# Experts of a node-block pair begin two eighths of a turn later, with norm and routing moved accordingly

**Trace summary.** One profiled execution on the slowest core, in us unless ns is written; L12 is line 12 of the kernel. 1 busy time (PEld: TensorE's weight loads), 2 busy tenths in 40 slices (PEclk: granted clock), 3 DMA queues, 4 the chain that ended last, 5 costly groups with the idle time before them and its releaser, 6 DMA issues.

```text
span 796.8 us, 14328 instructions
## 1 busy us (share of the span) xinstructions
PE 602.8 (76%) x4699; PEld 482.0 (60%) x4699; DVE 552.4 (69%) x1522; ACT 332.8 (42%) x679; POOL 463.5 (58%) x465
## 2 busy tenths in 40 slices
PE   3586757751658787888888778887878798888785
PEld 2221645640325676876777666776767687777673
DVE  8899969684444576765767576774757776776564
ACT  1692424434002434443524435353344445354564
POOL 5430488885777775765766666757557576672000
PEclk9665779885565998989999999989999999999997
DMA  9700011110333332333233222333233333231000
GB/s 258 219 1 1 20 44 46 39 40 20 101 107 101 98 103 81 95 88 88 86 94 86 87 84 84 93 94 87 73 87 93 86 95 95 85 101 40 14 1 17
DMA packets 45856, 62.36 MB, mean 78 GB/s; under 512 B 19771, under 2 KB 34728, under 8 KB 45800
## 3 DMA queue, kind: packets, MB, share of 16 engines
q0 software_dynamic: 18352, 46.26, 20.1%
q1 hardware_dynamic: 25634, 15.25, 6.8%
q10 hardware_dynamic: 1814, 0.20, 0.2%
HBM read 53.79 MB, written 7.89 MB: 77 GB/s over the span
## 4 chain that ended last, share of the span: by engine, by line
PE 33%; DVE 25%; issue 15%; POOL 11%; ACT 10%; DMA 4%; DVEq 1%; SPq 0%; ACTq 0%; POOLq 0%
PE ph L1498 11%; PE pagg L1425 10%; POOL rec_scratch L618 9%; DVE wide L1083 4%; PE py L1515 4%; ACT xt L1302 3%; DVE posf L814 3%; ACT xt L1297 3%; DMA stage<-h_scratch,gidx 3%; PE pagg L1437 2%; POOL stage L643 2%; ACT L1283 2%; DVE stage L969 2%; PE pmisc L1331 1%; PE pmisc L1472 1%
## 5 line engine op out<-in xcount | busy, mean ns | idle before, releaser
L643 POOL DMA_INDIRECT stage<-h_scratch,gidx x342 | 354.2, 1036 | 182.3 <-PE pagg L1425 90.0
L1297 ACT ACTIVATE xt<-ph,b1T,fac 128x256 f32<-128x256 f32 (+1 forms) x208 | 103.5, 547 | 197.0 <-PE ph L1498 196.7
L1425 PE MATMUL pagg<-stage 128*128 128x256 f16 x1026 | 162.7, 311 | 18.6 <-DMA stage<-h_scratch,gidx 17.5
L1071 DVE SCALAR_TENSOR_TENSOR xt<-xt,fac 128x512 f16<-128x512 f32 (+1 forms) x104 | 74.5, 716 | 128.7 <-ACT xt L1302 127.4
L1515 PE MATMUL py<-w1s,xt 128*128 128x256 f16 (+1 forms) x1200 | 151.8, 277 | 9.7 <-DVE xt L1071 9.4
L1498 PE MATMUL ph<-xt,w1p 128*128 128x256 f16 (+1 forms) x1248 | 156.2, 278 | 0.0
L1425 PEld LDWEIGHTS pagg<-stage 128*128 128x128 f16 x1026 | 118.2, 121 | 48.0 <-issue 22.8
L1515 PEld LDWEIGHTS py<-w1s,xt 128*128 128x128 f16 (+1 forms) x1200 | 118.1, 100 | 27.3 <-issue 8.5
L1498 PEld LDWEIGHTS ph<-xt,w1p 128*128 128x128 f16 x1248 | 122.8, 103 | 19.3 <-issue 1.4
L618 POOL DMA_INDIRECT rec_scratch<-cellrow,placeof x56 | 80.3, 1434 | 61.0 <-ACT cellrow L1212 44.2
L1083 DVE SCALAR_TENSOR_TENSOR wide<-py,comb,wide 128x256 f32<-128x256 f32 (+1 forms) x200 | 87.5, 477 | 3.6 <-PE py L1515 0.8
(11 more groups left out here) (275 smaller groups left out, 708.4 us busy)
## 6 DMA issues: line engine op xcount, KB each, us to landing
stage<-h_scratch,gidx POOLq DMA_INDIRECT x342, 2.8
xt<-in_x SPq DMA_DIRECT2D x1, 3072.0 KB
h_scratch<-hs SPq DMA_DIRECT2D x24, 128.0 KB, 1.7
out<-wide SPq DMA_DIRECT2D x12, 256.0 KB, 2.2
w1s<-in_L_ffn_w SPq DMA_DIRECT2D x1, 2048.0 KB, 12.8
w2s<-in_L_ffn_w SPq DMA_DIRECT2D x1, 2048.0 KB, 10.5
rec_scratch<-w1p POOLq DMA_DIRECT2D x1, 929.0 KB, 10.4
rec_scratch<-cellrow,placeof POOLq DMA_INDIRECT x56
```

The lines of the kernel that those rows point to most:

```text
L643: pool.indirect_dma_start(G[:, c, :, :].rearrange("p s d -> p (s d)"), None, h_dram[:, :], bass.IndirectOffsetOnAxis(ap=gidx[:, q, c:c + 1 ...
L1071: v.scalar_tensor_tensor(hp[:, e % 2, 1, :, 0:n], hT[:, e % 2, :, 0:n], fac[:, 5:6], hp[:, e % 2, 0, :, 0:n], ALU.mult, ALU.subtract).then ...
L1297: ins = a.activation(hT[:, e % 2, m, 0:n], ph[e % 2][:, m * 2 * P:m * 2 * P + n], ACT.Gelu, bias=b1T[:, e * KC + m:e * KC + m + 1], scale= ...
L1425: ins = t.matmul(psum, lhsT=weights[s], rhs=rows[:, r, :], start=(first and n == 0), stop=(last and n == len(PARTS) - 1))
```

**Old kernel.**

| | before |
|---|---|
| median of 3 runs | 796.95 us (795.67 to 798.19) |
| profiled execution | 798.52 us, span 796.8 us |
| PE busy | 602.8 us (76%) |
| DVE busy | 552.4 us (69%) |
| POOL busy | 463.5 us (58%) |
| ACT busy | 332.8 us (42%) |
| chain that ended last, by engine | PE 33%, DVE 25%, issue 15%, POOL 11%, ACT 10% |
| stretch 511.8 to 559.7 us (one turn) | PE busy 38.31, DVE 31.47, POOL 29.84, ACT 19.74 us; PE clock 0.93 |

**Reference program.**

```python
h = layernorm(x) @ gnn_w
x = x + segment_sum(edge_weight[:, None] * h[dst], src, 3125) + gnn_b      # 50000 edges
tok = layernorm(x)
p = softmax(tok @ router_w.T)                # 8 experts
rw, re = top_k(p, 2);  rw = rw / rw.sum(-1)
y = tok
for e in range(8):
    g = gelu(tok @ w1[e] + b1[e])
    y = y + combine[:, e:e+1] * (g @ w2[e] + b2[e])
x = x + y
```

**Patch.**

`UP`, `DOWN` and `ADD`, the steps at which a pair's first expert has its first product, its second product and its addition, go from 3, 4, 5 to 5, 6, 7. Transposing the tokens and the router's logits go from step 2 to step 4; the steps of the norm go to steps 1, 2 and 3, the choice of experts from step 4 to step 6, and the transposed weights and the bias into the next turn. On VectorE the step's selections, the statistics, the Newton steps, the norm, the probabilities and the combination now stand ahead of `low_hidden`, which waits for ScalarE's high half; before, they stood behind it.

```diff
--- before.py
+++ after.py
@@ -380,7 +380,7 @@
 
         def added(e):
 
-            return e if e < 3 else e + 1
+            return e if e < 4 else e + 1
 
         def apart(eng):
 
@@ -406,7 +406,7 @@
             turn(NT + 1, (NT + 1) % 2, False, False, True)
 
 
-        UP, DOWN, ADD = 3, 4, 5
+        UP, DOWN, ADD = 5, 6, 7
 
         def table(h):
 
@@ -1054,7 +1054,7 @@
 
                 n = len(blocks(t))
                 dve.wait_ge(s_yb, t + 1)
-                dve.wait_ge(s_yacc, (NE + 1) * t + 3)
+                dve.wait_ge(s_yacc, (NE + 1) * t + 4)
                 v.scalar_tensor_tensor(acc[:, q, 0:n, :], ptr[:, 0:n * D].rearrange("p (a d) -> p a d", a=n), fac[:, 10:11], acc[:, q, 0:n, :],
                                        ALU.mult, ALU.add).then_inc(s_yacc, 1)
 
@@ -1136,39 +1136,39 @@
                         take_sum(t * 2 - 1, 1, t - 1)
                     if s == 4 and agg:
                         take_sum(t * 2, 0, t)
-                    select_next()
-                    u, e, old = hidden_at(s, DOWN, t)
-                    if mid if old else exp:
-                        low_hidden(u, e)
                     if s == 3 and ahead:
                         rest_of_hot(t * 2 + 1, 1)
                     if s == 7 and ahead:
                         rest_of_hot(t * 2 + 2, 0)
-                    if mid and s == 0:
+                    select_next()
+                    if mid and s == 1:
                         statistics(t - 1)
+                    if mid and s == 2:
+                        newton(1)
                     if mid and s == 3:
+                        newton(2)
+                        apply_norm(t - 1)
+                    if mid and s == 6:
+                        probabilities(t - 1)
+                        combine(t - 1, 1 - q)
+                    while now[1] < len(todo) and todo[now[1]][0] <= s:
+                        select_next()
+                    u, e, old = hidden_at(s, DOWN, t)
+                    if mid if old else exp:
+                        low_hidden(u, e)
+                    if mid and s == 3:
+                        residual(t - 1, 1 - q)
+                    if mid and s == 5:
                         top_logit(t - 1)
-                        residual(t - 1, 1 - q)
-                    if mid and s == 4:
-                        probabilities(t - 1)
-                    if mid and s == 6:
-                        low_weights(t - 1)
+                    if exp and s == 1:
+                        low_weights(t - 2)
+                    if exp and s == 3:
+                        add_bias(t - 2, q)
                     u, e, old = hidden_at(s, ADD, t)
                     if mid if old else exp:
                         add_expert(u, q if not old else 1 - q, e)
-                    if mid and s == 7:
-                        add_bias(t - 1, 1 - q)
-                    if mid and s == 0:
-                        newton(1)
-                    if mid and s == 1:
-                        newton(2)
-                        apply_norm(t - 1)
-                    if mid and s == 2:
+                    if mid and s == 4:
                         low_tokens(t - 1, 1 - q)
-                    if mid and s == 4:
-                        combine(t - 1, 1 - q)
-                    while now[1] < len(todo) and todo[now[1]][0] <= s:
-                        select_next()
             turns(dve, turn)
 
         @block.scalar
@@ -1304,20 +1304,20 @@
             def turn(t, q, agg, mid, exp):
                 ahead = agg and not last_pair(t)
                 for s in range(NE):
-                    if mid and s == 2:
+                    if mid and s == 4:
                         copy_tokens(t - 1, 1 - q)
-                    if mid and s == 3:
+                    if mid and s == 5:
                         copy_logits(t - 1)
                     if ahead and s == 2:
                         round_hot(t * 2 + 1, 1)
                     if ahead and s == 6:
                         round_hot(t * 2 + 2, 0)
-                    if mid and s == 5:
-                        copy_weights(t - 1)
+                    if exp and s == 0:
+                        copy_weights(t - 2)
                     u, e, old = hidden_at(s, UP, t)
                     if mid if old else exp:
                         hidden(u, e)
-                    if mid and s == 3:
+                    if mid and s == 5:
                         exponentials(t - 1)
             turns(act, turn)
 
@@ -1457,7 +1457,7 @@
 
             def transpose_tokens(t):
                 pe.wait_ge(s_x2, t + 1)
-                wait(pe, s_yacc, (NE + 1) * (t - 1) + 4)
+                wait(pe, s_yacc, (NE + 1) * (t - 1) + 5)
                 for i in blocks(t):
                     for c in range(KC):
                         ins = t_.transpose(ptr[:, c * 2 * P + i * P:c * 2 * P + (i + 1) * P], x2[:, i, c * P:(c + 1) * P], ident[:, :])
@@ -1530,12 +1530,12 @@
             def turn(t, q, agg, mid, exp):
                 ahead = agg and not last_pair(t)
                 for s in range(NE):
-                    if mid and s == 2:
+                    if mid and s == 4:
                         transpose_tokens(t - 1)
-                    if mid and s == 5:
-                        transpose_weights(t - 1, 1 - q)
-                    if mid and s == 6:
-                        bias(t - 1)
+                    if exp and s == 0:
+                        transpose_weights(t - 2, q)
+                    if exp and s == 2:
+                        bias(t - 2)
                     if agg and s < 4:
                         aggregate(t * 2, 0, s)
                     elif ahead:
```

**Estimate beforehand.** TensorE, busy about 80% of a turn with holes waiting for VectorE, was taken to set the pace. Gaining 9 - 6 = 3 us per turn, 33 us over eleven, less about 5 us fill and drain, gave 769 us (748 to 796).

**Outcome.** Faster: a run takes 5.2% less time than it did.

The kernel after takes 755.11 us (median, 752.09 to 762.46), against 797.57 us for the kernel before in the same comparison: ratio 0.9477, 95% interval 0.9400 to 0.9553, about 42 us faster. The forecast was 769 us.

A forecast was written before the change was run, and what follows sets the result against it.

The forecast's parts named there:

- slow matmuls: On TensorE behind the waits for expert weights, tokens and the weights' low half: estimated 2.5 us per turn.
- three waits: TensorE waiting for VectorE: expert weights 2.9, normalised tokens 1.9, weights' low half 1.7 us, 6.5 together; should nearly go.
- new wait of 3.4 us: TensorE in step 6: the second product needs the low half, now behind the choice of experts; a 3.4 us stall.
- 1.6 us of slow matmuls: On TensorE behind the new stall in step 6: about 1.6 us a turn.
- another 1 us a turn in steps 1 and 3: Selections and norm now precede the low half in these steps, which may cost 1 us.
- filling and draining: Two more steps to fill and drain at the ends of the run give back about 5 us.
- sum of a turn: Net gain per turn: 9 - 6 = 3 us, 33 us over eleven turns.
- way to a slower kernel: Second product delayed about 3 us in each of steps 1 and 3: turns lengthen 2 us, time near 822 us.
- estimate of a turn: Length of a turn before the change: eight turns in 383 us, 47.9 us each.

**Why the prediction was right, with a gain forecast too small.**

The main cause of the 42 us is that TensorE no longer waits for VectorE's results of the norm and the routing. In eight steady turns its idle time fell from 59.1 to 28.4 us, 3.8 us a turn, and the same matmuls took 0.5 us a turn less. That makes the turn 40.8 us instead of 45.2, which saves 51.7 us over the twelve turns between the first and the last transposition of tokens; a fill that is 8.7 us longer takes part of it back.

Two runs bear this out from either side. In the kernel before, unshifted, putting the transposition of the expert weights and the bias behind three more groups of matmuls (and ScalarE's copy of the weights behind its gelu) removed only the two waits for the weights and their low half, 36.3 us in eight turns, with most of the slow matmuls; the time fell from 798.2 to 725.9 us (ratio 0.909, 0.904 to 0.914). In the kernel after, putting the choice of experts behind the low half of the hidden values cut the one wait left from 28.4 to 9.5 us in eight turns and brought the time from 755.1 to 706.7 us (one run). That VectorE's selections, now placed ahead of its wait for ScalarE's high half, carry the gain is refuted: with them put back to the end of the step, eight turns took 327.7 us against 326.6. Put ahead in the kernel before, with nothing else changed, they are worth 18 us (ratio 0.978, 0.973 to 0.984): in most turns they split the wait for the tokens in two, behind which the matmuls are no longer slow, and shorten the wait for the expert weights by 3.9 us in eight turns. With the shift and the spread the waits for the tokens and the weights are gone anyway.

Point by point:

- That three waits for the expert weights, the tokens and the weights' low half, 6.5 us a turn, would go: right. They were (22.9 + 15.4 + 13.4) / 8 = 6.5 us and are gone.
- That slow matmuls follow these waits, 2.5 us a turn: right. The same matmuls took 302.5 us in eight turns before and 279.4 in the kernel with the choice of experts behind the low half, where the clock was granted in full throughout, so all slow matmuls cost 2.9 us a turn (by the one run of that kernel).
- That a new wait of 3.4 us would stand in step 6, where the choice of experts was put ahead of the low half: right, 3.55 us in every turn.
- That 1.6 us of slow matmuls would follow it: too small. By the same comparison it is (298.2 - 279.4) / 8 = 2.35 us. So the new wait costs 5.9 us a turn, more than half of the 10.4 us that the old waits and their slow matmuls had cost.
- That work ahead of the low half would cost another 1 us a turn in steps 1 and 3: wrong. In the eight turns every wait of TensorE for a low half is the one of step 6. VectorE still arrived early: at steps 0, 1 and 2 of one turn it sat idle for 0.84, 0.35 and 0.52 us ahead of the low half, and in step 3 TensorE never waited.
- A fourth wait was not in the sum at all: before, TensorE waited 2.4 to 2.8 us for a low half at the start of three of the eight turns, those at which VectorE's loop goes round, 7.7 / 8 = 1.0 us a turn. VectorE sits idle at such an edge in both kernels (2.35 us up to 554.53 us before, 2.30 us up to 520.07 us after; why so long is not shown). Before, it then began step 0 behind TensorE, which had begun it at 552.28; after, ahead of TensorE, which began it at 521.91 because it had waited in step 6 and was slow behind that. So TensorE no longer sees the edge. Part of the wait came back (1.5 us in three of eight turns) in the kernel that had the choice of experts behind the low half again.
- That filling and draining cost 5 us: too small for the fill. With the experts two steps later, the first pair's transposition stands 57.3 us behind the first gather instead of 48.6, at the pace of GpSimd's gathers; the end is not longer (27.0 against 28.0 us).

The sum of a turn as measured is thus 6.5 + 1.0 + 2.9 - 3.55 - 2.35 = 4.5 us, near the 4.4 seen, where 3 us were forecast; and it holds for twelve intervals and not eleven. The direction and the mechanism were right. Of the 1.5 us by which the sum of a turn was short, 1.0 is the cost put on steps 1 and 3, which did not come, and 1.0 the wait at the loop's edge, which was left out; the slow matmuls behind the old waits add 0.4, and the new wait and its slow matmuls, both sized too small, take back 0.9. The way to a slower kernel that was named, delays of 3 us in each of steps 1 and 3, did not happen; its own terms (2 us in each of eleven turns, and 5 us) give 824 us rather than 822.

The estimate of a turn, 47.9 us, was too long as well: it came from eight waits in a window of 383 us, where the transpositions lie 45.2 us apart on average (between 42.5 and 47.8). It was not in the sum.

**What to carry to other kernels.**

Where an engine waits in program order for another's short chain of small operations, first move the consumer later by a few groups of other work: with three groups that alone gave 72 us here, more than the 42 us of shifting the whole pipeline. The shift itself was worth 91 us (one run) once the choice of experts stood behind the low half. Where a chain is moved ahead of a wait to fill idle time, ask what it waits for itself: the choice of experts waited for exponentials that ended 2.0 us later than the high half from which the low half is made, so it turned idle time into delay. And count a wait of TensorE with the slow matmuls behind it, as long as its rows show them.

**What the runs showed of the hardware.**

Whether a wait costs more than its length differed sharply. Granted clock of stretches around the wait for the tokens, in the kernel before (busy, a wait of 2.1 us, behind it) and in the kernel with only the weights' transposition and the bias put later (a wait of 1.5 us inside the first stretch, behind it):

```profile
511.80:515.75 3.95, 3.94 (x37) 3.39 (x34) 3.85 (x16) 1.77 (x4) 3.04 (x4) 1.00 0.37 112
515.75:517.85 2.10, 0.01 (x1) 0.02 (x1) 2.03 (x8) 0.49 (x1) 1.49 (x3) 1.00 0.22 66
517.85:521.10 3.25, 3.25 (x22) 2.79 (x23) 3.10 (x7) 1.08 (x2) 2.05 (x2) 0.61 0.29 81
```

```profile
477.00:479.36 2.36, 0.87 (x8) 0.53 (x7) 2.29 (x10) 1.33 (x3) 1.83 (x2) 1.00 0.29 85
479.36:482.00 2.64, 2.64 (x24) 2.60 (x25) 2.49 (x6) 1.11 (x3) 2.03 (x3) 1.00 0.32 95
```

Behind the first the clock is 0.61 of full speed, behind the second 1.00. Behind the new wait of step 6 it is 0.50, half of 2.4 GHz, for 5.3 us:

```profile
554.70:557.40 2.70, 2.70 (x13) 1.92 (x14) 2.52 (x6) 0.00 (x0) 1.02 (x2) 0.50 0.55 151
557.40:560.00 2.60, 2.60 (x15) 1.82 (x13) 0.88 (x2) 0.00 (x0) 0.51 (x1) 0.50 0.22 64
```

The Trainium skill, page "TensorE: Matmul & The Clock Gate", section "What's actually happening", says that the clock has only two levels, full and half; the 0.50 and 1.00 here agree, and 0.61 is a stretch with both in it: its second half (519.50 to 521.10 us) shows 0.50. Length alone does not decide: in the kernel before, a wait of 2.8 us (at 557.9 us) was followed by twelve matmuls in 1.30 us at a granted clock of 1.00, and no run here settles why. So the price is best read from the rows behind each wait. That is why the small move of the weights' transposition and the bias gave so much: it took away 30.8 us of idle time in eight turns and, with it, 20.7 us of slow matmuls.
